# On-chip RoPE tables in bf16, an exact rounding pass, and an earlier transpose copy in a transformer layer kernel

## The chip, the cores and the metric

The kernel runs on one Trainium2 chip, on all eight cores. Each core computes one of the eight batch elements on its own; no data passes between cores. The time is device microseconds of the slowest core. A core has TensorE (PE in the rows), VectorE (DVE), ScalarE (ACT), GpSimd (POOL) and SyncE (SP), each with its own instruction stream, and they meet at semaphores. DMAs are issued from the SP and POOL queues.

## The reference

One post-norm transformer layer. With x of 2048 x 1024 per core, 16 heads of 64, and an inner width of 4096:

```python
cos, sin = _rope_tables(S, dh, x.dtype)          # angle = t * 10000**(-2i/64)
q = _apply_rope(q, cos, sin); k = _apply_rope(k, cos, sin)
attn = softmax(causal(q @ k.T * dh**-0.5)); x = layernorm(x + (attn @ v) @ w_out)
def _act_quant(x):
    scale = 127.0 / clip(max(abs(x), axis=-1), 1e-05)
    return clip(round(x * scale), -128.0, 127.0) / scale
def _weight_quant(w):
    scale = 1.0 / clip(mean(abs(w)), 1e-05)
    return clip(round(w * scale), -1.0, 1.0) / scale
bit = lambda x, w: _act_quant(x) @ _weight_quant(w).T
x = layernorm(x + bit(silu(bit(x, w_gate)) * bit(x, w_up), w_down))
```

## The kernel before

Everything is written out by hand inside `build_program`: each `@block.engine` piece appends to that engine's stream, and counters (`te`, `ve`, `se` for TensorE, VectorE, ScalarE, and one per DMA stream) carry the order between engines. An engine runs its stream strictly in the order of the text. Line numbers are those of the profile of the kernel before.

**QKV stage.** SP loads the constants, the identity and two f32 RoPE tables `s_cos` and `s_sin` of 128 x 2048 (L179). GpSimd loads x transposed and the QKV weights, cast to bf16 (L185 to L190), 24 DMAs. TensorE waits for all of these and then makes 64 groups of 8 matmuls for q and k (L207) and 32 for v (L221), into four PSUM banks `p_qk`. Group gi may start when ScalarE has copied group gi - 4 (L236); the v groups are copied by VectorE (L255). **RoPE** follows on VectorE for 16 channel chunks: `s_tmpA = q * cos` (L282), `s_tmpB = swapped q * sin` (L283), and their sum back into q or k (L285). The half-swapped copy `s_swp` is made by four GpSimd DMAs per chunk (L268, L270). There is one `s_swp`, so the DMAs of a chunk wait for L283 of the chunk before.

**Attention, stages 2 and 3.** Scores, Exp on ScalarE, the product with v, then the softmax division. VectorE also sums the absolute weights (L465). TensorE starts only after the last RoPE sum.

**Stage 4, out-projection and first layer norm.** Per tile of 128 tokens (16 tiles): out-projection, residual, layer norm, quantisation on VectorE (L961 to L971), a transpose on TensorE (L885), a copy (L977) and a store. At the same time ScalarE turns 96 weight chunks into ternary values with two Sign passes each (L996, L1000), GpSimd loads the chunks (`t_wst`) and stores the results.

**Stage 6, the feed-forward stage.** Four supertiles j of four token tiles k. The stream of TensorE for supertile j is: 32 gate and up groups (L1528, L1542); the down-projection of supertile j - 1 (L1502), whose weights `h_td` GpSimd loads in 256 KB pieces through two buffers (L1456); then 32 groups of four transposes of the quantised activations (L1563) into four PSUM banks `p6t`. After the last supertile its own down-projection follows. VectorE's stream is made by `V(...)` calls in this order for one j:

- per gate/up group: product with the silu (L1269), abs-max (L1275, L1279), and at the end of each tile the scales (`qhead`);
- `qchunks(j, k)`: for each tile four chunks of 1024 columns, each `z = h*scale + 512` (L1181), a cast to int16 (L1185), a comparison (L1187) and the result into `s_hq` (L1191). `s_hq` has three buffers, so `qchunks` of a tile waits for the transposes of the tile three before;
- `evacs(j, lo, hi)`: copies of transposed groups, eight per tile, from PSUM (L1248);
- `osbatch`: the down-projection's result of supertile j - 1 out of PSUM (L1204), one half of the columns at a time; `chainA`, `chainB`: its layer norm (L1210 to L1240). ScalarE's share of that (L1332 to L1341) stands ahead of its silu for supertile j + 1 (L1326), and the first silu also waits for four small VectorE instructions per tile that follow `chainB` (L1255 to L1264).

```python
            qchunks(j, 0)
            if j >= 1:
                osbatch(j - 1, 0)
            qchunks(j, 1)
            qchunks(j, 2)
            evacs(j, 0, 8)
            qchunks(j, 3)
            evacs(j, 8, 16)
            if j >= 1:
                osbatch(j - 1, 1)
            evacs(j, 16, 24)
```

Of the kernel before, what the change touches and what calls it, by code (L numbers as in the profile page):

```python
# [15 lines left out]
S = 2048  # L16
# [43 lines left out]
def build_program(stop_phase=99, debug=(), max_pairs=None, dbg_mode=None):  # L60
# [10 lines left out]
    d_cos = nc.dram_tensor("cosf", [128, S], F32, kind="ExternalInput").ap()  # L71
    d_sin = nc.dram_tensor("sinf", [128, S], F32, kind="ExternalInput").ap()
# [20 lines left out]
    with es:  # L93
# [81 lines left out]
        @block.sync  # L175
        def _(sy):
            for dst, src in [(s_consts[:], d_consts), (s_ident[:], d_ident),
                             (s_cos[:], d_cos), (s_sin[:], d_sin)]:
                dS.dinc(sy.dma_start(out=dst, in_=src))  # L179
        ph0_sync = dS.n  # L180

# [93 lines left out]
        def _(v):  # L275
            for ci in range(16):
# [23 lines left out]
        ctrs = ([dS, dC2, dG, dO, dAor, dWo, dTst[0], dTst[1], dTst[2], dTst[3], dAcc[0], dAcc[1], dAcc[2], dAcc[3], dXql[0], dXql[1], dOut, te, ve, se, ge, tpA, thrV, thrT, ts2, tv2]  # L300
# [437 lines left out]
        s_u = mk(scF, "f_u", [128, D], BF16)  # L738
        s_xqtm = mk(scF, "f_xqtm", [128, D], BF16)
# [17 lines left out]
        VE_PER = 22  # L757
# [49 lines left out]
        def _(sy):  # L807
# [6 lines left out]
            for nt in range(NT):  # L814
# [4 lines left out]
                sy.wait_ge(ve.h, ve4_0 + nt * VE_PER + 22)  # L819
# [33 lines left out]
        def _(t):  # L853
# [10 lines left out]
            for kind, nt in sched:  # L864
# [28 lines left out]
        def _(v):  # L893
# [23 lines left out]
            for nt in range(NT):  # L917
# [53 lines left out]
                ve.inc(v.scalar_tensor_tensor(s_xqtm[:], s_r1[:], -512.0, s_u[:],  # L971
# [107 lines left out]
        s_hq = [mk(scH, f"h_hq{i}", [128, INNER], BF16) for i in range(3)]  # L1079
# [29 lines left out]
        def hqb(j, k):  # L1109
            return s_hq[(j * NTS + k) % 3]  # L1110
# [35 lines left out]
        def V(key, fn, waits=(), drain=False):  # L1146
            ve_ops.append((key, fn, waits, drain))
# [104 lines left out]
        for j in range(NSUP):  # L1252
# [350 lines left out]
def _host_constants():  # L1603
    cons = np.tile(np.array(CONST_VALS, dtype=np.float32), (128, 1))
    ident = np.eye(128, dtype=ml_dtypes.bfloat16)
    inv_freq = (1.0 / (10000.0 ** (np.arange(0, DH, 2, dtype=np.float32) / DH))).astype(np.float32)
    t = np.arange(S, dtype=np.float32)
    freqs = t[None, :] * inv_freq[:, None]
    cos32 = np.cos(freqs).astype(np.float32)
    sin32 = np.sin(freqs).astype(np.float32)  # L1610
    cosf = np.tile(cos32, (4, 1))
    sinf = np.concatenate([-sin32, sin32, -sin32, sin32], axis=0)
# [9 lines left out]
    return cons, ident, np.ascontiguousarray(cosf), np.ascontiguousarray(sinf), masks, sel2, ones1  # L1622
# [24 lines left out]
```

## Time and profile before

| What | us |
|---|---|
| Median of two runs (2793.39 and 2806.57) | 2799.98 |
| The profiled execution's own time | 2794.13 |
| Its span, slowest core (core 2; the others from 2779.5) | 2792.5 |
| PE busy, in the span | 1581.5 |
| DVE busy | 1179.1 |
| ACT busy | 746.0 |

The span runs from the first to the last instruction of a core; 1.6 us lie around it. Busy times are sums over a stream and do not say what an engine waited for; a row of a timeline has that in square brackets at its end, as the idle time of the engine before the instruction and the instruction that ended it. An instruction that follows another without such a bracket waited for nothing but its own engine.

### The profile page before, as it was taken

To read this page: it belongs to the slowest core of one execution; us is meant where nothing else is said; L and a number is where in the kernel's file an instruction comes from. 1 tells how busy PE (TensorE), PEld (TensorE's weight loads), DVE (VectorE), ACT (ScalarE), POOL (GpSimd) and SP (SyncE) were. 2 spreads that over 40 slices of the span, in tenths; PEclk is the share of its full clock that TensorE was granted. 3 is DMA by queue.
4 is the path that set the end of the run, shared out by engine and by line. 5 is a ranking of instruction groups with operands and counts; after the bars stand their busy time and mean duration, and the time that the engine had idled before them with its cause. 6 is when DMAs were issued, how large, how long until landed. Compare 5 with 4: busy or idle time off the path is not lost.

```text
span 2792.5 us, 23090 instructions; the slowest of 8 cores (2779.5 to 2792.5 us)
## 1 busy us (share of the span) xinstructions
PE 1581.5 (57%) x6237; PEld 646.6 (23%) x6348; DVE 1179.1 (42%) x1887; ACT 746.0 (27%) x1177; POOL 430.7 (15%) x684
## 2 busy tenths in 40 slices
PE   0895029999999562111111029359655964696463
PEld 0342003223333121000000014134223422342221
DVE  0005543333334423332233414774476457545733
ACT  0320016666566204334444411001002200210000
POOL 1000211111111012333333410000110011002121
PEclk9997558888888656555555569679987998799897
DMA  9000223333322128999999974314422432332132
GB/s 169 19 1 23 59 70 94 96 109 95 95 95 96 49 62 186 194 177 209 199 217 224 229 185 154 96 36 145 136 68 83 153 120 67 108 127 76 59 122 98
DMA packets 166288, 321.12 MB, mean 115 GB/s; under 512 B 29827, under 2 KB 99718, under 8 KB 165894
## 3 DMA queue, kind: packets, MB, share of 16 engines
q0 software_dynamic: 71168, 216.31, 33.0%
q1 hardware_dynamic: 94998, 103.34, 11.6%
q8 instruction: 58, 0.95, 0.1%
q14 instruction: 64, 0.52, 0.1%
HBM read 250.13 MB, written 71.30 MB: 115 GB/s over the span
## 4 chain that ended last, share of the span: by engine, by line
PE 43%; DMA 25%; DVE 11%; issue 7%; ACT 7%; another core or an unknown queue 3%; DVEq 3%; POOL 2%; ACTq 0%; SPq 0%; POOLq 0%
DMA h_td<-ternd 7%; PE p6a L1528 7%; PE p6a L1542 7%; PE p_av L441 6%; PE p_sc L424 5%; PE p6a L1502 5%; DMA t_wst<-wuT 5%; DMA t_wst<-wgT 5%; DMA t_wst<-wdT 4%; PE p_qk L207 4%; ACT a_E L452 3%; PE p_sc L431 3%; PE p_qk L221 2%; PE p_R L684 2%
## 5 line engine op out<-in xcount | busy, mean ns | idle before, releaser
L452 ACT ACTIVATE a_E<-p_sc 128x512 bf16<-128x512 f32 x640 | 333.5, 627 | 196.1 <-PE p_sc L424 85.5
L424 PE MATMUL p_sc<-a_q,a_k 64*128 64x512 bf16 x640 | 241.8, 417 | 190.1 <-DMA e_sel<-sel 152.6
L1502 PE MATMUL p6a<-h_td,h_hqT 128*128 128x512 bf16 x1003 | 262.0, 406 | 150.9 <-DMA h_td<-ternd 138.4
L1528 PE MATMUL p6a<-h_tg,h_xql 128*128 128x512 bf16 x998 | 247.2, 388 | 91.5 <-DMA h_tu<-ternu 47.7
L885 PE MATMUL p_tr<-c_ident,f_xqtm 128*128 128x128 bf16 x128 | 16.2, 306 | 449.4 <-DVE f_xqtm L971 449.4
L1542 PE MATMUL p6a<-h_tu,h_xql 128*128 128x512 bf16 x1007 | 241.8, 381 | 0.9
L1456 POOL DMA_DIRECT2D h_td<-ternd x128 | 92.3, 722 | 909.1 <-PE p6a L1502 888.2
L1326 ACT ACTIVATE h_sg<-p6a,h_sc 128x512 bf16<-128x512 f32 x128 | 88.1, 688 | 426.2 <-PE p6a L1528 329.2
L465 DVE TENSOR_REDUCE t_msum<-t_wst 128x1 f32<-128x1024 f32 x96 | 116.1, 1219 | 189.2 <-DMA t_wst<-wdT 66.2
L1269 DVE TENSOR_TENSOR h_h<-h_sg,p6a 128x512 f32<-128x512 bf16 x128 | 87.9, 686 | 246.8 <-PE p6a L1542 193.3
L441 PE MATMUL p_av<-a_E,a_v 128*65 128x512 bf16 x640 | 188.2, 448 | 2.9 <-ACT a_E L452 2.9
L996 ACT ACTIVATE t_ta<-t_wst,p_thr 128x1024 bf16<-128x1024 f32 x96 | 110.1, 1147 | 283.3 <-DMA t_wst<-wuT 103.2
L1502 PEld LDWEIGHTS p6a<-h_td,h_hqT 128*128 128x128 bf16 x1024 | 98.0, 103 | 313.3 <-issue 232.9
L207 PE MATMUL p_qk<-a_xfm,a_wqk 128*128 128x512 bf16 x502 | 113.1, 386 | 77.5 <-DMA a_wv<-wqkv 77.0
L1528 PEld LDWEIGHTS p6a<-h_tg,h_xql 128*128 128x128 bf16 x1024 | 101.6, 100 | 215.1 <-issue 99.4
L1332 ACT ACTIVATE h_sg<-h_os 128x512 bf16<-128x512 f32 x16 | 10.1, 631 | 519.9 <-DVE h_os L1213 519.9
L424 PEld LDWEIGHTS p_sc<-a_q,a_k 64*128 64x128 bf16 x640 | 56.9, 95 | 354.6 <-issue 343.2
L1563 PE MATMUL p6t<-c_ident,h_hq 128*128 128x128 bf16 x512 | 50.4, 273 | 146.4 <-DVE h_hqT L1248 123.7
L930 DVE TENSOR_SCALAR f_st<-f_st,c_consts 128x1 f32<-128x1 f32 x16 | 4.4, 273 | 303.9 <-ACT f_tr L1007 303.9
L1542 PEld LDWEIGHTS p6a<-h_tu,h_xql 128*128 128x128 bf16 x1024 | 101.0, 99 | 123.3 <-issue 4.4
L885 PEld LDWEIGHTS p_tr<-c_ident,f_xqtm 128*128 128x128 bf16 x128 | 12.4, 137 | 456.4 <-issue 456.4
L255 DVE CAST a_v<-p_qk 128x512 bf16<-128x512 f32 x32 | 22.2, 694 | 222.1 <-PE p_qk L221 221.1
(132 smaller groups left out, 2141.8 us busy)
## 6 DMA issues: line engine op xcount, KB each, us to landing
t_wst<-wgT POOLq DMA_DIRECT2D x64, 512.0 KB, 7.3
t_wst<-wuT POOLq DMA_DIRECT2D x64, 512.0 KB, 6.4
t_wst<-wdT POOLq DMA_DIRECT2D x64, 512.0 KB, 5.6
h_td<-ternd POOLq DMA_DIRECT2D x128, 256.0 KB, 3.2
h_tg<-terng SPq DMA_DIRECT2D x32, 1024.0 KB, 6.3
h_tu<-ternu SPq DMA_DIRECT2D x32, 1024.0 KB, 8.7
f_xt<-x SPq DMA_DIRECT2D x16, 512.0 KB, 10.3
y1s<-f_y1n SPq DMA_DIRECT2D x16, 512.0 KB, 6.1
```

The source lines that it names most:

```text
L207: mm = t.matmul(pb[:], s_wqk[:, kc * 2048 + sl * 128: kc * 2048 + (sl + 1) * 128], s_xfm[:, kc * S + ntile * 512: kc * S + (ntile + 1) * 512],
L424: mm = t.matmul(pb[:], s_k[hp * 64: hp * 64 + 64, ch * S + kc * 128: ch * S + (kc + 1) * 128], s_q[hp * 64: hp * 64 + 64, ch * S + j * 512 ...
L441: mm = t.matmul(pv[:], s_v[:, vbase: vbase + 65], s_E[:, kc * 512:(kc + 1) * 512], start=(kc == 0), stop=(kc == nkc[(h, j)] - 1))
L452: se.inc(s.activation(s_E[:, kc * 512:(kc + 1) * 512], p_sc[kc % 4][:], AF.Exp, bias=-CSTAB, scale=0.125))
L465: tpA.inc(v.tensor_reduce(s_msum[:, i6:i6 + 1], s_wst[i6 % 3][:], AXX, ALU.add, apply_absolute_value=True))
L996: ts2.inc(s.activation(s_ta[i6 % 4][:], s_wst[(NWCH + i6) % 3][:], AF.Sign, bias=s_thr[:, 4 + mi6:5 + mi6], scale=1.0))
L1269: V(("hTT", j, gi), lambda v, j=j, gi=gi, o=o, k=k: v.tensor_tensor(s_h[k][:, o * 512:(o + 1) * 512], s_sg[gi % 2][:], p_a[1 if gi % 2 == ...
L1326: SEO(("silu", j, gi), lambda s, j=j, gi=gi, k=k: s.activation(s_sg[gi % 2][:], p_a[0 if gi % 2 == 0 else 2][:], AF.Silu, scale=sc2c(j, k, ...
L1456: dTd[dn % 2].dinc(g.dma_start(out=outap, in_=inap))
L1502: mm = t.matmul(p_a[k][:], s_hqT[k][:, kc * 128:(kc + 1) * 128], s_td[dn % 2][:, kk * 512:(kk + 1) * 512], start=(g2 == 0 and kk == 0), st ...
L1528: mm = t.matmul(pg[:], s_xql[j % 2][:, kc * 512 + k * 128:kc * 512 + (k + 1) * 128], s_tg[gs % 2][:, kc * 512:(kc + 1) * 512], start=(kc = ...
L1542: mm = t.matmul(pu[:], s_xql[j % 2][:, kc * 512 + k * 128:kc * 512 + (k + 1) * 128], s_tu[gs % 2][:, kc * 512:(kc + 1) * 512], start=(kc = ...
```

## The change

Three edits.

1. **RoPE tables on the chip.** The two table loads go. SP loads `s_ifr` (per-partition frequency in two parts, and a sign) and then, in four pieces of 128 x 512, the token index into `s_gm`; each piece after the first waits until VectorE has finished the piece before (`c * 26`). VectorE makes the angle, reduces it to one turn with a rounding by int16, and clamps it; ScalarE takes the sine; VectorE puts on the sign. The same again, shifted by a quarter turn, for the cosine: 26 VectorE and two ScalarE instructions per piece, ahead of everything else in both streams. `s_cos` and `s_sin` are now bf16.
2. **A second comparison in both quantisations.** `(z - 0.5 >= i)` is joined by `(z + 0.5 >= i)` and the two are added: two more VectorE instructions per tile in stage 4 (128 x 1024) and per chunk in stage 6 (128 x 1024).
3. **Stage 6 buffers and order.** `s_hq` has two buffers in place of three, and `evacs(j, 0, 8)` and `evacs(j, 8, 16)` each stand one `qchunks` earlier.

```diff
+        s_cos = mk(scA, "a_cos", [128, S], BF16)
+        s_sin = mk(scA, "a_sin", [128, S], BF16)
...
+            sy.wait_ge(dS.h, ph0_sync)
+            for c in range(4):
+                if c >= 1:
+                    sy.wait_ge(tbv.h, c * 26)
+                dS.dinc(sy.dma_start(out=s_gm[:],
+                                     in_=d_t128[:, c * 512:(c + 1) * 512]))
...
+                v.wait_ge(dS.h, dS_tch[c])
...
+                    if br == 0:
+                        tb_sin[c] = tbv.n
+                        v.wait_ge(tbs.h, 2 * c + 1)
+                        v.drain()
+                        tbv.inc(v.tensor_scalar(s_sin[:, sl], s_sin[:, sl],
+                                                s_ifr[:, 2:3], CC(0.0),
+                                                ALU.mult, ALU.add))
+                    else:
+                        tb_cos[c] = tbv.n
+                        v.wait_ge(tbs.h, 2 * c + 2)
...
+                s.wait_ge(tbv.h, tb_sin[c])
+                tbs.inc(s.activation(s_sin[:, sl], s_gs[:], AF.Sin))
+                s.drain()
+                s.wait_ge(tbv.h, tb_cos[c])
+                tbs.inc(s.activation(s_cos[:, sl], s_gs[:], AF.Sin))
...
-        s_hq = [mk(scH, f"h_hq{i}", [128, INNER], BF16) for i in range(3)]
+        s_u3 = mk(scH, "h_u3", [128, 1024], BF16)
+        s_hq = [mk(scH, f"h_hq{i}", [128, INNER], BF16) for i in range(2)]
...
-                if c == 0 and gt >= 3:
-                    pj, pk = divmod(gt - 3, NTS)
+                if c == 0 and gt >= 2:
+                    pj, pk = divmod(gt - 2, NTS)
...
+                V(None, lambda v: v.scalar_tensor_tensor(
+                    s_u3[:], s_z2[:], 0.5, s_i2[:], ALU.add, ALU.is_ge),
+                    drain=True)
+                V(None, lambda v: v.tensor_tensor(
+                    s_u2[:], s_u2[:], s_u3[:], ALU.add), drain=True)
...
             qchunks(j, 1)
+            evacs(j, 0, 8)
             qchunks(j, 2)
-            evacs(j, 0, 8)
+            evacs(j, 8, 16)
             qchunks(j, 3)
-            evacs(j, 8, 16)
```

VectorE's stream began with the ones column of v (`a_v`) and the copies of the v groups:

```order
L240 UNCONDITIONAL_BRANCH
L245 MEMSET a_v 128x16 x16
L246 NO_OP
L255 CAST a_v<-p_qk 128x8x64 x32
L274 UNCONDITIONAL_BRANCH
```

It now begins with the table work of the first piece (`a_gm` is the loaded token index, `a_gs` the angle, `a_gt` and `a_gi` the rounded turn):

```order
L221 TENSOR_SCALAR a_ga<-a_gm,a_ifr,c_consts 128x512
L224 TENSOR_SCALAR a_gt<-a_gm,a_ifr,c_consts 128x512
L228 TENSOR_TENSOR a_ga<-a_ga,a_gt 128x512
L232 TENSOR_SCALAR a_gs<-a_ga,c_consts 128x512
L238 TENSOR_SCALAR a_gm<-a_gs,c_consts 128x512
L241 CAST a_gi<-a_gm 128x512
L243 CAST a_gt<-a_gi 128x512
L245 SCALAR_TENSOR_TENSOR a_gu<-a_gm,a_gt 128x512
L249 SCALAR_TENSOR_TENSOR a_gt<-a_gt,a_gu 128x512
```

These nine and 17 more stand four times over ahead of what the stream began with. ScalarE's stream, which began with the 64 copies out of `p_qk`, now begins with eight sines:

```order
L284 ACTIVATE a_sin<-a_gs 128x512
L287 ACTIVATE a_cos<-a_gs 128x512
L284 ACTIVATE a_sin<-a_gs 128x512
L287 ACTIVATE a_cos<-a_gs 128x512
L284 ACTIVATE a_sin<-a_gs 128x512
L287 ACTIVATE a_cos<-a_gs 128x512
L284 ACTIVATE a_sin<-a_gs 128x512
L287 ACTIVATE a_cos<-a_gs 128x512
L338 UNCONDITIONAL_BRANCH
L345 ACTIVATE a_q<-p_qk 128x512 x32
```

The copies are the same and stand behind the sines. In stage 6, VectorE, supertile 1, where it goes from the last chunk of tile 3 (`h_h3`, quantised into `h_hq1`) to the transposed copies of tile 1 (`h_hqT1`) in the kernel before:

```order
L1181 TENSOR_SCALAR h_z2<-h_h3,h_sc2,c_consts 128x1024
L1185 CAST h_i2<-h_z2 128x1024
L1187 SCALAR_TENSOR_TENSOR h_u2<-h_z2,h_i2 128x1024
L1191 SCALAR_TENSOR_TENSOR h_hq1<-h_i2,h_u2 128x1024
L1248 COPY h_hqT1<-p6t0 128x512
L1248 COPY h_hqT1<-p6t1 128x512
```

And the same place now, from the last two copies of tile 1 to tile 3's first chunk:

```order
L1373 COPY h_hqT1<-p6t2 128x512
L1373 COPY h_hqT1<-p6t3 128x512
L1301 TENSOR_SCALAR h_z2<-h_h3,h_sc2,c_consts 128x1024
L1305 CAST h_i2<-h_z2 128x1024
L1307 SCALAR_TENSOR_TENSOR h_u2<-h_z2,h_i2 128x1024
L1310 SCALAR_TENSOR_TENSOR h_u3<-h_z2,h_i2 128x1024
L1313 TENSOR_TENSOR h_u2<-h_u2,h_u3 128x1024
L1316 SCALAR_TENSOR_TENSOR h_hq1<-h_i2,h_u2 128x1024
```

A chunk has six instructions in place of four, and all of tile 3's chunks stand behind the copies of tile 1. In the same way all of tile 2's chunks stand behind the copies of tile 0.

## Rows read from the trace of the kernel before

**Rows 1.** Chain of waits in order of time, whole run: start, us, what.

```profile
0.00 76.86 another core or an unknown queue
...
1638.89 17.31 DMA h_tu<-ternu
```

**Rows 2.** DMA queues, 0 to 80 us: packets, MB, share.

```profile
q1 hardware_dynamic: 576, 2.14, 9.0%
```

**Rows 3.** Timeline, VectorE, RoPE stage: start, us, what, idle before.

```profile
256.16 2.29 DVE L282 TENSOR_TENSOR a_tmpA<-a_q,a_cos 128x2048 bf16<-128x2048 bf16 x1 [3.62 <-DMA a_swp<-a_q]
258.37 2.28 DVE L283 TENSOR_TENSOR a_tmpB<-a_swp,a_sin 128x2048 bf16<-128x2048 bf16 x1
260.74 1.22 DVE L285 TENSOR_TENSOR a_q<-a_tmpA,a_tmpB 128x2048 bf16<-128x2048 bf16 x1
265.61 2.29 DVE L282 TENSOR_TENSOR a_tmpA<-a_q,a_cos 128x2048 bf16<-128x2048 bf16 x1 [3.64 <-DMA a_swp<-a_q]
```

**Rows 4.** Group of VectorE instructions, out-projection stage: busy, mean, idle before.

```profile
L930 DVE TENSOR_SCALAR f_st<-f_st,c_consts 128x1 f32<-128x1 f32 x16 | 4.4, 273 | 303.9 <-ACT f_tr L1007 303.9
```

**Rows 5.** Timeline, TensorE, feed-forward stage, supertiles 0 and 1.

```profile
1826.43 3.57 PE L1563 MATMUL p6t<-c_ident,h_hq 128*128 128x128 bf16 x32 [33.09 <-DVE h_hqT L1248]
...
2093.74 3.38 PE L1563 MATMUL p6t<-c_ident,h_hq 128*128 128x128 bf16 x32 [17.26 <-DVE h_hqT L1248]
...
2139.39 3.57 PE L1528 MATMUL p6a<-h_tg,h_xql 128*128 128x512 bf16 x8 [20.66 <-ACT h_sg L1326]
```

**Rows 6.** Timeline, VectorE, feed-forward stage, supertile 1.

```profile
2073.20 2.74 DVE L1248 COPY h_hqT<-p6t 128x512 bf16<-128x512 bf16 x8 [14.53 <-PE p6t L1563]
2076.04 0.81 DVE L1181 TENSOR_SCALAR h_z<-h_h,h_sc,c_consts 128x1024 f32<-128x1024 f32 x1
...
2080.37 0.81 DVE L1181 TENSOR_SCALAR h_z<-h_h,h_sc,c_consts 128x1024 f32<-128x1024 f32 x1
...
2093.18 2.96 DVE L1248 COPY h_hqT<-p6t 128x512 bf16<-128x512 bf16 x8
```

**Rows 7.** Waits of VectorE, 1770 to 2790 us: total, times, longest.

```profile
DVE h_os L1204 <- PE p6a L1502: 165.1, 5, 50.7
```

**Rows 8.** Groups of VectorE instructions, whole run, shapes apart.

```profile
L1187 DVE SCALAR_TENSOR_TENSOR h_u<-h_z,h_i 128x1024 bf16<-128x1024 f32 x64 | 78.4, 1225 | 5.9
...
L1181 DVE TENSOR_SCALAR h_z<-h_h,h_sc,c_consts 128x1024 f32<-128x1024 f32 x64 | 52.1, 814 | 6.5 <-issue 0.4
...
L1185 DVE CAST h_i<-h_z 128x1024 int16<-128x1024 f32 x64 | 45.3, 708 | 6.5 <-issue 0.9
...
L922 DVE TENSOR_TENSOR f_y<-f_xt,p_o 128x512 f32<-128x512 f32 x32 | 20.4, 680 | 4.7 <-PE p_o L872 4.7
...
L285 DVE TENSOR_TENSOR a_q<-a_tmpA,a_tmpB 128x2048 bf16<-128x2048 bf16 x8 | 9.8, 1225 | 0.7
...
L1156 DVE TENSOR_SCALAR h_st<-h_st,c_consts 128x1 f32<-128x1 f32 x16 | 4.4, 273 | 1.5
```

**Rows 9.** DMA issues, whole run: size, median us from issue to landing.

```profile
h_td<-ternd POOLq DMA_DIRECT2D x128, 256.0 KB, 3.2
...
f_xt<-x SPq DMA_DIRECT2D x16, 512.0 KB, 10.3
...
xqs<-f_xqst SPq DMA_DIRECT2D x16, 256.0 KB, 8.7
```

**Rows 10.** Timeline, ScalarE, first copies of the QKV stage.

```profile
81.94 0.60 ACT L236 ACTIVATE a_q<-p_qk 128x512 bf16<-128x512 f32 x1
...
88.79 0.60 ACT L236 ACTIVATE a_q<-p_qk 128x512 bf16<-128x512 f32 x1 [1.13 <-PE p_qk L207]
```

**Rows 11.** Timeline, GpSimd, DMA issues at the start and in stage 4.

```profile
13.71 0.73 POOL L190 DMA_DIRECT2D a_wv<-wqkv  x1
...
1601.56 0.55 POOL L781 DMA_DIRECT2D ternd<-t_ta  x1 [5.31 <-ACT t_ta L996]
...
1603.64 1.25 POOL L781 DMA_DIRECT2D ternd<-t_ta  x1
```

More of the change, by code:

```diff
@@ L176, in _ @@
         def _(sy):
-            for dst, src in [(s_consts[:], d_consts), (s_ident[:], d_ident),
-                             (s_cos[:], d_cos), (s_sin[:], d_sin)]:
+            for dst, src in [(s_consts[:], d_consts), (s_ident[:], d_ident)]:
                 dS.dinc(sy.dma_start(out=dst, in_=src))
+            dS.dinc(sy.dma_start(out=s_ifr0[:], in_=d_ifrq))
         ph0_sync = dS.n
+        s_ga = mk(scA, "a_ga", [128, 512])
+        s_gt = mk(scA, "a_gt", [128, 512])
+        s_gm = mk(scA, "a_gm", [128, 512])
@@ L182, in _ @@
+        tbv_end = tbv.n
+        @block.scalar
+        def _(s):
+            for c in range(4):
+                sl = slice(c * 512, (c + 1) * 512)
+                s.wait_ge(tbv.h, tb_sin[c])
[3 more added lines that the diff above has]
+                tbs.inc(s.activation(s_cos[:, sl], s_gs[:], AF.Sin))
+                s.drain()
+        tbs_end = tbs.n
         @block.gpsimd
@@ L275, in _ @@
         def _(v):
+            v.wait_ge(tbs.h, tbs_end)
+            v.drain()
             for ci in range(16):
@@ L970, in _ @@
                 v.drain()
-                ve.inc(v.scalar_tensor_tensor(s_xqtm[:], s_r1[:], -512.0, s_u[:],
+                ve.inc(v.scalar_tensor_tensor(s_u3q[:], s_z[:], 0.5, s_r1[:],
+                                              ALU.add, ALU.is_ge))
+                v.drain()
+                ve.inc(v.tensor_tensor(s_u[:], s_u[:], s_u3q[:], ALU.add))
+                v.drain()
+                ve.inc(v.scalar_tensor_tensor(s_xqtm[:], s_r1[:], -513.0, s_u[:],
                                               ALU.add, ALU.add))
@@ L1109, in hqb @@
         def hqb(j, k):
-            return s_hq[(j * NTS + k) % 3]
+            return s_hq[(j * NTS + k) % 2]
         te_all6 = {}
@@ L1605, in _host_constants @@
     ident = np.eye(128, dtype=ml_dtypes.bfloat16)
[L1606 to L1612, printed above, removed]
+    if64 = 1.0 / (10000.0 ** (np.arange(0, DH, 2, dtype=np.float64) / DH))
+    if64t = np.tile(if64, 4)
+    hi = if64t.astype(np.float32)
+    lo = (if64t - hi.astype(np.float64)).astype(np.float32)
+    sgn = np.concatenate([-np.ones(32), np.ones(32), -np.ones(32),
+                          np.ones(32)]).astype(np.float32)
+    ifrq = np.stack([hi, lo, sgn, np.zeros(128, np.float32)],
+                    axis=1).astype(np.float32)
+    t128 = np.tile(np.arange(S, dtype=np.float64), (128, 1)).astype(np.float32)
     kl = np.arange(128)[:, None]
```

100 lines of the change are left out of this document (86 added, 14 removed).

## The prediction

> **What bounds the kernel now.** I read the chain of waits in order of time first, to find which engine ends each stage, then the timelines of the engines that the change touches, and last the groups by form for the prices.
>
> At the start nothing computes for 77 us: the chain's first piece is the loading [rows 1]. TensorE then runs its 96 groups without a gap. Next comes RoPE, which is VectorE's alone, since attention waits for its last sum. Its cycle is read off two starts of L282: 265.61 - 256.16 = 9.45 us per chunk [rows 3]. In it stand 2.29 and 2.28 us for the two products, and then the path from the end of L283 to the next L282, about 4.95 us, in which the swap DMAs run; the sum L285 lies beside them.
>
> In stage 4 VectorE is no bound: of each tile it spends 303.9 / 16 = 19 us idle before L930, where ScalarE comes late because its Square stands behind the Sign passes [rows 4]. The stage ends with the weight stream, and the chain goes on through the first weight loads of stage 6 [rows 1].
>
> In stage 6 the question is who is late after each down-projection. TensorE waits 33.09 us for VectorE's first copy in supertile 0, and in supertile 1 it waits 17.26 us inside the transposes and 20.66 us before the third gate group [rows 5]. VectorE waited 14.53 us for the first transpose of supertile 1, then ran on without a gap through tile 3's chunks and the copies [rows 6]. So once the down-projection is over VectorE's stream is the path, down to the small instructions that release the silu. Before that it has time to spare: it waits 165.1 us in five waits for the down-projection [rows 7].
>
> **The change, part by part.** The sum is made on the profiled execution's own 2794.1 us, 5.9 below the median of the runs shown.
>
> *RoPE in bf16.* L282 and L283 have one f32 operand and take 2.29 and 2.28 us. L285, all bf16 and of the same shape, takes 1.225 us [rows 8]. With bf16 tables the two products become instructions of that kind. Each chunk saves 2.29 + 2.28 - 2 x 1.225 = 2.12 us, and the swap path behind L283 stays as long as it was. 16 x 2.12 = 34 us off the path. If the operand type does nothing, 0.
>
> *Tables at the start.* VectorE was idle here, so the 26 instructions per piece cost nothing by themselves; the question is when ScalarE gets to its first PSUM copy, because TensorE's fifth group waits for it. Per piece there are 13 tensor_scalar, 5 tensor_tensor, 4 scalar_tensor_tensor and 4 casts on 128 x 512. A tensor_scalar takes 814 ns on 1024 columns and 273 on one, so half way, 543. A tensor_tensor on 512 f32 columns takes 680. A scalar_tensor_tensor takes 1225 on 1024 columns and no row has it on 512; half of 1225 is 612, the tensor_tensor beside it 680, and I take 690. A cast takes 708 on 1024, and about 430 with the tensor_scalar's slope of 0.53 ns per column [rows 8]. Sum: 7.06 + 3.40 + 2.76 + 1.72 = 14.9 us. The gap between two instructions of a quantisation chunk is (4.33 - 0.81 - 0.71 - 1.225 - 1.225) / 4 = 0.09 us, from the two starts of L1181 [rows 6]; 26 x 0.09 = 2.3. Two sines by turns with VectorE: no row shows a sine, the nearest is ScalarE's copy of the same shape, 0.60 us [rows 10]; with hand-offs I take 0.85 each. One piece is 18.9 us.
>
> The loads of `s_gm` add to that. They stand in line with the 24 weight loads, and between pieces nothing hides them, since the buffer is free only when its piece is done. No row has this transfer under this load. The nearest are 256 KB in 3.2 us on an idle machine, 256 KB in 8.7 us and 512 KB in 10.3 us in the crowded stage 4 [rows 9]. I take 6.5 us with the issue for pieces 0, 1 and 2 and 3 for the last, whose load falls after the weights have landed. The constants must be in before: 5.5 us. ScalarE is then free at 5.5 + 6.5 + 4 x 18.9 + 6.5 + 6.5 + 3 = 103.6 us, and the first copy is done at 104.3. Before, the fifth group's copy started at 88.79 us, so its matmuls (8, 1.73 us) started at 87.0 [rows 10]. The delay is 104.3 - 87.0 = 17 us, and all later groups keep it. With loads of 3 us throughout it is 7; with 10.8 us for all four it is 32; with constants late too, 39.
>
> The tables' own loads shrink from 2.14 MB, 9.0% of 80 us or 7.2 us of all the DMA engines, to about half [rows 2]. TensorE may start 3.6 us earlier, but the fifth group does not, so this gives nothing now; if the tables were done in time it would be the term, -3.6. So the start has -3.6 and +39 as its ends.
>
> *Stage 4.* Two instructions per tile, 1.225 + 0.69 + 0.18 = 2.1 us, fall in 19 us of idle time. Cost 0; without that cover 16 x 2.1 = 34 us. The last tile is quantised behind six further Sign pairs as well, so the end of the stage doesn't move.
>
> *Stage 6, the second comparison.* It is the same form as L1187, 1.225 us. The bf16 sum on 1024 columns is half the columns of L285; with a fixed part of 0.14 us (2 x 680 - 1225 ns) that is 0.69, rounded up [rows 8]. With two gaps of 0.09 a chunk grows by 2.1 us, from 4.33 to 6.43, and a tile's four by 8.4, from 17.3 to 25.7. In supertile 0 there is no down-projection to hide them: 4 x 8.4 = 33.6 us on the path. In supertiles 1 to 3, tiles 0 and 1 hide under the down-projection (14.53 us were free there [rows 6], and tile 2 leaves), and tile 3's 8.4 us are on the path.
>
> *Stage 6, the order.* The copies of tile 0 wait for transposes that TensorE runs only after the down-projection. Before, tile 2 was quantised ahead of that wait; the copies now stand in front of it, and the smaller `s_hq` would force it anyway. Behind the waiting copy are queued all of tiles 2 and 3, and behind those the rest. So tile 2's 25.7 us come after the down-projection too. Supertiles 1 to 3: 3 x (25.7 + 8.4) = 102.3 us. The last one delays the final down-projection in the same way. In supertile 0 the order moves nothing, since the copies have no other wait.
>
> Stage 6 is 33.6 + 102.3 = 136 us. If the bf16 sum took 1.225 us, 24 more chunks' and 16 chunks' 0.53 us would add 21; if VectorE's stream had some slack there that the rows hide, less, and 59 if tile 2 stayed hidden.
>
> **A rule weighed.** GpSimd's DMA issues got longer beside VectorE's work: L781 takes 0.55 us as a rule and 1.25 us at 1603.64, when VectorE is in stage 4's casts; at the start the last of the 24 issues ends at 14.4 us [rows 11]. The Trainium skill, "SBUF — State Buffer", section "SBUF: two separate sides", says why: a tensor_scalar or cast in a two-port mode locks GpSimd out of the port through which it writes descriptors, so DMAs issued there starve. This trace agrees as to the issue (0.55 against 1.25). By that rule the table work would slow the weight loads. VectorE's first piece starts at about 12 us, when 2.4 us of issuing are left, so by the rows it is at most 3 us on loads that take until 77. Were it to last as long as the loading, it would be a rival, below.
>
> **The sum.** 2794.1 - 34 + 17 + 0 + 136 = 2913. The runs' median stands 5.9 above the profiled time; I add half of it: 2916 us.
>
> **Rivals.**
> 1. *The tables are done in time*, by short loads and overlapping gaps: the start gives -3.6 in place of +17, 2895. For it: VectorE is quite idle. Against it: 75.6 us of serial work alone, counted from 12, end at 87.6, past the fifth group's 87.0, and the loads come on top.
> 2. *A crowded start.* Each piece's load takes 10.8 us and the constants are late: +39, 2938. For it: the DMA queues are full until 70 us. The starving of GpSimd by the whole table work goes in here: if the weight loads stretched by 20 us, TensorE would start at 97 and the fifth group at 107, so +20, little more than forecast.
> 3. *The bf16 forms don't run at L285's rate*: no gain in RoPE (+34) and the sum at 1.225 (+21), 2971. L285 stands against it.
> 4. *Not slower: tile 2's chunks keep their cover.* If TensorE reached tile 0's transposes before the down-projection ended VectorE would never be late with tile 2, and only 33.6 + 3 x 8.4 = 59 us remain in stage 6: 2794 - 34 - 3.6 + 59 = 2815 with the tables in time, 2836 without. It decides from the point where that first copy is released 25.7 us, tile 2's length, ahead of the down-projection's end. Against it: TensorE's stream has all of the down-projection ahead of these transposes, and the wait for them was 14.53 us [rows 6].
>
> **How the numbers follow.** The forecast 0.70, rivals 1 and 2 0.10 each, rival 3 0.05, rival 4 0.05. The range 2884 to 2946 takes in the start's ends but for its corner and the noise of the runs. A measurement here tells about 2%, 56 us, from no change. All cases but rival 4 are slower by more: slower 0.93, same 0.05, faster 0.02 for what I have not seen.
>
> **What would show it.** In the trace after: L393 and L394 at 1.2 us and a RoPE cycle of 7.3 us; the eighth sine ending near 103 us and TensorE idle for about 20 us after four groups; chunks of 6.4 us in stage 6; after each down-projection two tiles of chunks behind the first copies, 51 us, with TensorE waiting 26 us twice where it waited 17 once; L930's idle time down by 2 us a tile. Wrong would be a transposed copy of tile 0 that doesn't wait, a chunk sum at another length, or a RoPE cycle that stays at 9.4.

## The result

The changed kernel takes 2934.49 us (median of 11 runs) against 2804.74 (10 runs), a ratio of 1.046, with 1.0437 to 1.0484 as its 95% interval: slower by 4.6%, where 2916 us, range 2884 to 2946, was forecast. The profiled execution took 2925.67 us, 131.5 more than the one before. Its page is that of core 5:

```profile
span 2924.0 us, 23780 instructions; the slowest of 8 cores (2909.0 to 2924.0 us)
...
PE 1598.4 (55%) x6348; PEld 648.6 (22%) x6348; DVE 1357.3 (46%) x2151; ACT 751.2 (26%) x1186; POOL 429.9 (15%) x684
```

VectorE is busy for 178 us more (1357.3 against 1179.1), and the time rose by 131: part of the added work was hidden, and part of the added time is waiting and no work.

The page before was core 2's. To compare like with like, I took the same stages on core 5 in both traces, where the span rose from 2791.4 to 2924.0:

| Stage, core 5 | Before | After | Difference |
|---|---|---|---|
| start to VectorE's last copy of v | 243.7 | 274.5 | +30.8 |
| from there to the load of the masks (RoPE) | 147.6 | 113.9 | -33.7 |
| to the first score matmul | 3.7 | 5.3 | +1.7 |
| to the first gate matmul (attention, stage 4) | 1250.2 | 1249.6 | -0.6 |
| feed-forward stage to the end | 1146.3 | 1280.7 | +134.5 |

Over the eight cores, each against itself, the start grew by 28.4 to 33.3 us (30.8 in the mean), RoPE fell by 33.4 to 33.8 (33.6), and the feed-forward stage grew by 131.4 to 139.8 (136.3). Attention and stage 4 changed by -15.4 to +2.3, -7.2 in the mean, so core 5's -0.6 is not typical there.

**The start.** In the chain of waits the table pieces appear as four loads (start, us, what) behind that of the frequencies, with VectorE's and ScalarE's work on each piece between them:

```profile
1.99 6.92 DMA a_ifr<-ifrq
8.98 9.34 DMA a_gm<-t
...
37.90 7.92 DMA a_gm<-t
...
63.71 6.94 DMA a_gm<-t
...
88.54 2.80 DMA a_gm<-t
```

ScalarE's timeline, which answers to [rows 10], has the first sine at 29.02, the eighth at 109.61, and the copies behind it:

```profile
27.72 1.28 ACT L284 ACT_TABLE_LOAD   x1 [27.72 <-DVE a_gs L264]
29.02 0.63 ACT L284 ACTIVATE a_sin<-a_gs 128x512 bf16<-128x512 f32 x1
...
109.61 0.63 ACT L287 ACTIVATE a_cos<-a_gs 128x512 bf16<-128x512 f32 x1 [7.87 <-DVE a_gs L264]
110.36 1.28 ACT L345 ACT_TABLE_LOAD   x1
111.66 2.06 ACT L345 ACTIVATE a_q<-p_qk 128x512 bf16<-128x512 f32 x4
```

Four copies in a row without a bracket are the four PSUM banks that had been full since 79.7 us. TensorE's timeline shows the hole:

```profile
71.30 8.39 PE L316 MATMUL p_qk<-a_xfm,a_wqk 128*128 128x512 bf16 x32 [71.30 <-DMA a_wv<-wqkv]
112.40 3.15 PE L316 MATMUL p_qk<-a_xfm,a_wqk 128*128 128x512 bf16 x7 [32.71 <-ACT a_q L345]
```

Seven matmuls in 3.15 us is over 0.4 each, where 0.216 is usual. The stretches (columns: us, PE, PEld, DVE, ACT and POOL busy, granted clock, DMA share, GB/s) have the reason in the granted clock:

```profile
71.30:74.00 2.70, 2.70 (x7) 0.98 (x8) 2.33 (x6) 0.00 (x0) 0.00 (x0) 1.00 0.00 0
74.00:80.00 6.00, 5.69 (x27) 2.35 (x24) 5.22 (x9) 0.00 (x0) 0.00 (x0) 1.00 0.00 0
80.00:112.00 32.00, 0.00 (x0) 0.00 (x0) 22.54 (x54) 4.14 (x6) 0.00 (x0) 0.57 0.02 8
112.40:116.00 3.60, 3.60 (x9) 1.28 (x10) 0.00 (x0) 1.32 (x3) 1.66 (x4) 0.50 0.16 36
116.00:120.00 4.00, 4.00 (x14) 1.56 (x13) 0.00 (x0) 1.19 (x2) 0.32 (x1) 0.70 0.39 98
120.00:274.40 154.40, 154.36 (x716) 69.76 (x713) 21.52 (x31) 34.63 (x58) 0.00 (x0) 1.00 0.00 1
```

It reads 1.00 (2.4 GHz) up to the end of the fourth group, fell while TensorE idled, and stood at 0.50 (1.2 GHz) when it resumed. For the first row the reading does not fit the work: its seven matmuls took 0.39 us each, the rate of the row with 0.50 (0.40), and only those after 74 us took 0.21. So TensorE ran its first matmuls at the half rate too. The kernel before did the same, on core 5:

```profile
76.30:79.10 2.80, 2.77 (x7) 1.01 (x8) 0.00 (x0) 0.00 (x0) 0.00 (x0) 1.00 0.00 0
79.10:84.00 4.90, 4.90 (x24) 2.25 (x23) 0.00 (x0) 2.97 (x4) 0.00 (x0) 1.00 0.00 0
```

What the change adds is a second such stretch, behind the hole.

**RoPE.** VectorE's timeline, as [rows 3], now with all three instructions at 1.23 us and a cycle of 289.88 - 282.63 = 7.25 us:

```profile
282.63 1.23 DVE L393 TENSOR_TENSOR a_tmpA<-a_q,a_cos 128x2048 bf16<-128x2048 bf16 x1 [3.23 <-DMA a_swp<-a_q]
283.77 1.22 DVE L394 TENSOR_TENSOR a_tmpB<-a_swp,a_sin 128x2048 bf16<-128x2048 bf16 x1
285.08 1.23 DVE L396 TENSOR_TENSOR a_q<-a_tmpA,a_tmpB 128x2048 bf16<-128x2048 bf16 x1
289.88 1.22 DVE L393 TENSOR_TENSOR a_tmpA<-a_q,a_cos 128x2048 bf16<-128x2048 bf16 x1 [3.57 <-DMA a_swp<-a_q]
```

**Stage 6.** The two new instructions among VectorE's groups (busy, mean ns, idle before), and L1044, which answers to [rows 4]:

```profile
L1310 DVE SCALAR_TENSOR_TENSOR h_u<-h_z,h_i 128x1024 bf16<-128x1024 f32 x64 | 78.4, 1225 | 5.9
...
L1313 DVE TENSOR_TENSOR h_u<-h_u 128x1024 bf16<-128x1024 bf16 x64 | 44.3, 692 | 5.9
...
L1044 DVE TENSOR_SCALAR f_st<-f_st,c_consts 128x1 f32<-128x1 f32 x16 | 4.4, 273 | 263.0 <-ACT f_tr L1126 263.0
```

VectorE's timeline at supertile 1, as [rows 6]:

```profile
2098.93 2.74 DVE L1373 COPY h_hqT<-p6t 128x512 bf16<-128x512 bf16 x8 [23.16 <-PE p6t L1688]
2101.77 0.81 DVE L1301 TENSOR_SCALAR h_z<-h_h,h_sc,c_consts 128x1024 f32<-128x1024 f32 x1
...
2108.20 0.81 DVE L1301 TENSOR_SCALAR h_z<-h_h,h_sc,c_consts 128x1024 f32<-128x1024 f32 x1
...
2127.31 2.96 DVE L1373 COPY h_hqT<-p6t 128x512 bf16<-128x512 bf16 x8
```

A chunk is 6.43 us, and tile 2's four stand between the copies of tiles 0 and 1. VectorE now idles 23.16 us before the first copy, where it idled 14.53, and is late afterwards. TensorE's first row below is from supertile 0, where a wait follows each tile (24 to 25 us) in place of 33.09 and 16.61. The others, as [rows 5], are supertile 1, where it waits for the copies of two tiles, 25.67 and 27.90 us, where it had one such wait, of 17.26:

```profile
1813.86 3.57 PE L1688 MATMUL p6t<-c_ident,h_hq 128*128 128x128 bf16 x32 [24.20 <-DVE h_hqT L1373]
...
2127.88 3.57 PE L1688 MATMUL p6t<-c_ident,h_hq 128*128 128x128 bf16 x32 [25.67 <-DVE h_hqT L1373]
2159.35 3.57 PE L1688 MATMUL p6t<-c_ident,h_hq 128*128 128x128 bf16 x32 [27.90 <-DVE h_hqT L1373]
...
2199.31 3.57 PE L1653 MATMUL p6a<-h_tg,h_xql 128*128 128x512 bf16 x8 [20.93 <-ACT h_sg L1451]
```

The last wait, for the silu behind the layer norm, is the same as before (20.66).

### The profile page after: what moved, and what is told of

The parts are those of the page before. It is cut to its first block, busy times and chain, and to the rows that moved or that the text cites. A ratio compares the mean times of both kernels' runs of the same rounds, so it can differ in the third digit from the quotient of the medians.

```text
span 2924.0 us, 23780 instructions; the slowest of 8 cores (2909.0 to 2924.0 us)
## 1 busy us (share of the span) xinstructions
PE 1598.4 (55%) x6348; PEld 648.6 (22%) x6348; DVE 1357.3 (46%) x2151; ACT 751.2 (26%) x1186; POOL 429.9 (15%) x684
## 4 chain that ended last, share of the span: by engine, by line
PE 41%; DMA 26%; DVE 16%; issue 7%; ACT 6%; DVEq 3%; POOL 2%; ACTq 0%; SPq 0%; POOLq 0%
DMA h_td<-ternd 7%; PE p6a L1653 7%; PE p6a L1667 6%; PE p_sc L537 6%; PE p_av L554 6%; DMA t_wst<-wuT 5%; PE p6a L1627 5%; DMA t_wst<-wgT 5%; DMA t_wst<-wdT 4%; PE p_qk L316 4%; PE p_sc L544 3%; ACT a_E L565 2%; PE p_qk L330 2%; PE p_R L797 2%; DVE h_u L1307 2%
## 5 line engine op out<-in xcount | busy, mean ns | idle before, releaser
L316 PE MATMUL p_qk<-a_xfm,a_wqk 128*128 128x512 bf16 x512 | 115.1, 389 | 104.0 <-DMA a_wv<-wqkv 71.3
L1044 DVE TENSOR_SCALAR f_st<-f_st,c_consts 128x1 f32<-128x1 f32 x16 | 4.4, 273 | 263.0 <-ACT f_tr L1126 263.0
L544 PE MATMUL p_sc<-a_masks,c_ident 128*128 128x512 bf16 x256 | 119.7, 468 | 0.0
```

The lines of the kernel that those rows point to most:

```text
L316: mm = t.matmul(pb[:], s_wqk[:, kc * 2048 + sl * 128: kc * 2048 + (sl + 1) * 128], s_xfm[:, kc * S + ntile * 512: kc * S + (ntile + 1) * 512],
L544: mm = t.matmul(pb[:], s_ident[:], s_masks[:, r * 512:(r + 1) * 512], start=False, stop=True)
```

## The experiments

Each ran on one chip beside runs of the kernel before; ratios are to those. 1% is 28 us. "The changed kernel" stands at 1.046.

**1. Tables from DRAM in bf16.**

```diff
-            dS.dinc(sy.dma_start(out=s_ifr0[:], in_=d_ifrq))
+            dS.dinc(sy.dma_start(out=s_cos[:], in_=d_cos))
+            dS.dinc(sy.dma_start(out=s_sin[:], in_=d_sin))
...
-                dS.dinc(sy.dma_start(out=s_gm[:],
-                                     in_=d_t128[:, c * 512:(c + 1) * 512]))
...
-                tbs.inc(s.activation(s_sin[:, sl], s_gs[:], AF.Sin))
...
```

VectorE's 104 and ScalarE's 8 table instructions and the four loads of pieces are gone; the tables come in bf16, [128, S], as two inputs.

> The changed kernel, but with the two tables loaded from DRAM as bf16 (0.5 MB each) and none of the table work on VectorE and ScalarE. My account: the wait of TensorE for ScalarE's first copy goes (the fifth group starts near 82 us instead of 112.4) and so do some 3 us of slow clock after it; everything behind moves up by 33 us, to about 2901 us against 2934 for the changed kernel, while the RoPE cycle stays at 7.3 us. Rival, that the late start is not passed on (a later stage waits for something else): no change, 2934. Rival, that the table work slowed the weight loads: TensorE's first matmul would come earlier than 71.3 us.

Measured: 2891.63 us, ratio 1.0329 [1.0276, 1.0381], 1.3% or 37 us below the changed kernel. TensorE starts at 72.17 us and runs its 96 groups without a gap; the first score comes at 358.2 us instead of 393.7 on core 5, 35 us earlier (36 in the mean of the cores), where 33 had been expected. The late start was passed on whole. The first matmul came no earlier than the 71.3 us of the changed kernel, so the table work had not slowed the weight loads.

**2. The same work, in another place of ScalarE's stream.**

```diff
-            for c in range(4):
-                sl = slice(c * 512, (c + 1) * 512)
-                s.wait_ge(tbv.h, tb_sin[c])
-                tbs.inc(s.activation(s_sin[:, sl], s_gs[:], AF.Sin))
...
+            for i in range(4):
+                _sine(s, i)
+        SINE_AT = {5: 4, 11: 5, 18: 6, 24: 7}
...
                                     p_qk[gi % 4][:], AF.Copy))
+                if gi in SINE_AT:
+                    _sine(s, SINE_AT[gi])
```

`_sine(s, i)` is the sine number i with its wait. Four of the eight stay ahead of the copies, and the others follow the copies of groups 5, 11, 18 and 24.

> The changed kernel with all its table work kept, but pieces 2 and 3's four sines stand among ScalarE's PSUM copies (behind copies 5, 11, 18 and 24) instead of ahead of all of them. If only the order on ScalarE makes the start late, TensorE is not held after four groups and the time falls by about 30 us, to 2904, although VectorE and ScalarE do the same work; each sine costs up to two table loads of 1.28 us, which the 1.1 us of idle time per copy and the four banks take up. Rival, that the amount of table work is what counts: about 2934.

Measured: 2893.36 us, ratio 1.0329 [1.0282, 1.0377], the same as without any table work; the first score comes at 359.4 us in the mean of the cores, against 359.1 in run 1. ScalarE's timeline has a sine between two copies:

```profile
83.18 0.60 ACT L348 ACTIVATE a_q<-p_qk 128x512 bf16<-128x512 f32 x1 [1.13 <-PE p_qk L319]
83.67 0.62 ACT L283 ACTIVATE a_sin<-a_gs 128x512 bf16<-128x512 f32 x1
84.90 0.60 ACT L348 ACTIVATE a_q<-p_qk 128x512 bf16<-128x512 f32 x1 [0.61 <-PE p_qk L319]
```

So in this order the 104 VectorE and 8 ScalarE instructions cost nothing that the times show. The four sines ahead of the copies end at 64.7 us, before TensorE's first matmul; it is the other four, which wait for pieces 2 and 3, that cost 37 us when they too stand ahead of all copies. I had expected two table loads around each sine. There was one before the first sine and one before the first copy, and none for the sines between copies: once the second table was in, both functions ran from it.

**3. The old order in stage 6.**

```diff
-        s_u3 = mk(scH, "h_u3", [128, 1024], BF16)
-        s_hq = [mk(scH, f"h_hq{i}", [128, INNER], BF16) for i in range(2)]
+        s_hq = [mk(scH, f"h_hq{i}", [128, INNER], BF16) for i in range(3)]
...
-                    s_u3[:], s_z2[:], 0.5, s_i2[:], ALU.add, ALU.is_ge),
+                    hqb(j, k)[:, cols], s_z2[:], 0.5, s_i2[:], ALU.add, ALU.is_ge),
...
             qchunks(j, 1)
-            evacs(j, 0, 8)
             qchunks(j, 2)
-            evacs(j, 8, 16)
+            evacs(j, 0, 8)
             qchunks(j, 3)
+            evacs(j, 8, 16)
```

(Each tile again waits for the transposes of the tile three before; that line is not shown. SBUF has no room for a third row buffer beside `s_u3`, so the second comparison is kept in the chunk's own destination.)

> The changed kernel with the feed-forward stage's order of before (tile 2's chunks ahead of the first transposed copies) and three buffers for the quantised rows; the second comparison stays, its result kept in the buffer that the chunk will fill. My account: tile 2's chunks are again under the down-projection in supertiles 1 to 3, 3 x 25.7 = 77 us less, 2857. Rival, that VectorE's stream is as long in either order and the order gives nothing: 2934.

Measured: 2856.67 us, ratio 1.0197 [1.0153, 1.0241], 2.6% or 74 us below. TensorE waits once for a tile again, after a short wait in front:

```profile
2103.15 3.57 PE L1688 MATMUL p6t<-c_ident,h_hq 128*128 128x128 bf16 x32 [6.02 <-DVE h_hqT L1373]
2132.11 3.57 PE L1688 MATMUL p6t<-c_ident,h_hq 128*128 128x128 bf16 x32 [25.39 <-DVE h_hqT L1373]
```

The 6.02 us are new: the cover was not quite long enough. The second half of a down-projection lasts some 51 us here, and two tiles of six-instruction chunks with the four copies out of PSUM take 54. The transpose stages are 52.1, 49.2 and 48.6 us long against 71.2 with the new order, not 45.5, which is what 71.2 - 25.7 would be. The traces give the order less than the 74 us of the ratios, which are good to some 14 us: stage 6 is 68 us shorter in the mean of the cores, 65 of it in these three stages, where 77 had been expected.

**4. No second comparison in stage 6.** That part of the rounding is left out.

```diff
-                V(None, lambda v: v.scalar_tensor_tensor(
-                    s_u3[:], s_z2[:], 0.5, s_i2[:], ALU.add, ALU.is_ge),
-                    drain=True)
-                V(None, lambda v: v.tensor_tensor(
-                    s_u2[:], s_u2[:], s_u3[:], ALU.add), drain=True)
...
-                                           -513.0, s_u2[:], ALU.add,
+                                           -512.0, s_u2[:], ALU.add,
```

> The changed kernel without the second comparison and its sum in the feed-forward stage (that part of the rounding is left out), the new order kept. My account: 2.1 us less per chunk, 16 chunks in supertile 0 and 8 on the path in each of the others, 40 x 2.1 = 84 us less, 2850. Rival, that only tile 3's chunks count behind the down-projection: 28 x 2.1 = 59 us less, 2875.

Measured: 2840.13 us, ratio 1.0140 [1.0099, 1.0182], 3.2% or 90 us below, on the side of 84 and not of 59 (in the traces stage 6 is 88 us shorter in the mean of the cores). VectorE's timeline has chunks of 68.02 - 63.69 = 4.33 us and both tiles still behind the copies:

```profile
2060.66 2.94 DVE L1367 COPY h_hqT<-p6t 128x512 bf16<-128x512 bf16 x8 [33.74 <-PE p6t L1682]
2063.69 0.81 DVE L1300 TENSOR_SCALAR h_z<-h_h,h_sc,c_consts 128x1024 f32<-128x1024 f32 x1
...
2068.02 0.81 DVE L1300 TENSOR_SCALAR h_z<-h_h,h_sc,c_consts 128x1024 f32<-128x1024 f32 x1
...
2080.83 2.96 DVE L1367 COPY h_hqT<-p6t 128x512 bf16<-128x512 bf16 x8
```

A transpose stage is 54.4 to 54.8 us, 71.2 less two tiles of 8.4.

**5. No second comparison in stage 4.** That part of the rounding is left out.

```diff
-                ve.inc(v.scalar_tensor_tensor(s_u3q[:], s_z[:], 0.5, s_r1[:],
-                                              ALU.add, ALU.is_ge))
...
-                ve.inc(v.tensor_tensor(s_u[:], s_u[:], s_u3q[:], ALU.add))
...
-                ve.inc(v.scalar_tensor_tensor(s_xqtm[:], s_r1[:], -513.0, s_u[:],
+                ve.inc(v.scalar_tensor_tensor(s_xqtm[:], s_r1[:], -512.0, s_u[:],
```

> The changed kernel without the second comparison and its sum in stage 4 (that part of the rounding is left out). My account: the 2.1 us per tile lie in VectorE's idle time before L1044, so no change: 2934, within 7 us, and L1044's idle time per tile rises from 16.4 us to about 18.5. Rival, that stage 4's chain runs over VectorE: up to 34 us less, 2900.

Measured: 2926.32 us, ratio 1.0492 [1.0454, 1.0530], whose interval overlaps that of the changed kernel: no change. The idle time in front of the statistics takes up what was left out. On core 5 it goes from 263.0 to 296.5 us, the expected 2.1 us a tile; on core 7, this page's, from 264.4 to:

```profile
L1043 DVE TENSOR_SCALAR f_st<-f_st,c_consts 128x1 f32<-128x1 f32 x16 | 4.4, 273 | 309.7 <-ACT f_tr L1120 309.7
```

**6. No reloads between the table pieces.**

```diff
-                if c >= 1:
-                    sy.wait_ge(tbv.h, c * 26)
-                dS.dinc(sy.dma_start(out=s_gm[:],
-                                     in_=d_t128[:, c * 512:(c + 1) * 512]))
+            dS.dinc(sy.dma_start(out=s_g0, in_=d_t128[:, 0:512]))
...
+                tbv.inc(v.tensor_scalar(s_gm[:], s_g0, CC(512.0 * c),
+                                        CC(0.0), ALU.add, ALU.add))
```

The positions 0 to 511 are loaded once, and each piece begins with an addition of 512 c.

> The changed kernel, but only the first piece of the token index is loaded; pieces 1 to 3 are made from it by one more VectorE instruction each (0.55 us), so that no piece waits for a load. My account: the waits of 8.1, 7.2 and 3.0 us between pieces go and about 4 x 0.64 us come, the eighth sine ends near 94 us instead of 110.2, the fifth group starts 16 us earlier, at about 96, and the time is 2918. Rival, that the table work itself, not its loads, makes the start late: under 5 us less.

Measured: 2917.07 us, ratio 1.0438 [1.0407, 1.0470]. The time alone can't tell this from the changed kernel, but the trace can. TensorE's timeline, against 112.40 and 32.71 us:

```profile
69.50 9.74 PE L317 MATMUL p_qk<-a_xfm,a_wqk 128*128 128x512 bf16 x32 [69.50 <-DMA a_wv<-wqkv]
99.74 30.48 PE L317 MATMUL p_qk<-a_xfm,a_wqk 128*128 128x512 bf16 x127 [20.50 <-ACT a_q L346]
```

This page is core 2's. Against core 2 of the changed kernel (113.15 and 394.8 us) the fifth group is 13.4 us earlier, of 16 expected, and the first score, at 382.3 us, 12.5 earlier. The idle time between pieces was a part of the start's delay; the serial work is the larger part. The clock had fallen in this shorter hole as well:

```profile
99.70:105.00 5.30, 5.26 (x13) 1.90 (x14) 0.00 (x0) 1.97 (x4) 1.98 (x4) 0.50 0.35 88
```

**7. The kernel before, with bf16 tables from DRAM alone.**

```diff
-        s_cos = mk(scA, "a_cos", [128, S])
-        s_sin = mk(scA, "a_sin", [128, S])
+        s_cos = mk(scA, "a_cos", [128, S], BF16)
+        s_sin = mk(scA, "a_sin", [128, S], BF16)
```

> The kernel before with bf16 tables from DRAM and nothing else. My account: RoPE 34 us shorter, the first matmul up to 5 us earlier, so 2804 - 36 = about 2768, ratio 0.987. Rival, that attention's start waits for something other than RoPE: no change.

Measured: 2756.12 us, ratio 0.9869 [0.9842, 0.9895]: the good half of the change by itself. The first score comes at 360.7 us, 36 before that of the same core, 0, in the kernel before: 34 are RoPE's, and the first matmul stands 5 us earlier.

**8. And the quantised rows written in place.** This asks for the opposite of the change's third edit: no tile behind the down-projection.

```diff
-            return s_hq[(j * NTS + k) % 3]
+            return s_h[k][:].bitcast(BF16)[:, 0:INNER]
...
             qchunks(j, 2)
-            evacs(j, 0, 8)
             qchunks(j, 3)
+            evacs(j, 0, 8)
             evacs(j, 8, 16)
```

> The kernel before with bf16 tables from DRAM, and in the feed-forward stage each tile's quantised rows written over the f32 rows they come from (the chunk's own columns are already read), so that no tile waits for a buffer and all four tiles are quantised ahead of the first transposed copies. My account: tile 3's 17.3 us move under the down-projection in supertiles 1 to 3, of which 14.5 us were free: 3 x 14.5 = 43 us less than with the bf16 tables alone, about 2725. Rival, that TensorE's side becomes late instead (transposes and copies by turns): half of that or less.

Measured: 2714.65 us, ratio 0.9718 [0.9688, 0.9749], 1.5% or 42 us below run 7. The transpose stages are 23.3, 25.1 and 23.4 us long, against 37.0, 37.4 and 37.3.

**9. And four buffers for the down-projection's weights.** Writing in place leaves room for them.

```diff
-        s_td = [mk(scH, f"h_td{i}", [128, 2 * 512], BF16) for i in range(2)]
+        s_td = [mk(scH, f"h_td{i}", [128, 2 * 512], BF16) for i in range(4)]
...
-                if dn >= 2:
-                    pdn = dn - 2
+                if dn >= 4:
+                    pdn = dn - 4
```

> The kernel of the run before (bf16 tables, quantised rows in place) with four buffers of down-projection weights instead of two. TensorE's 256 matmuls need 0.216 us each, 55 us, of the 100 to 110 us of a down-projection, and the rest are waits for the 256 KB loads. If two loads in flight are the limit, a down-projection falls to 60 to 70 us. The one after supertile 3 has nothing else behind it: 35 us less; in the others VectorE's four tiles (69 us and the 3 us of copies out of PSUM) become the limit, 20 to 30 us less each, in all 100 to 120 us, to about 2610. Rival, that the DMA engines or GpSimd's issuing (0.72 us each) set the rate: under 20 us less, 2700.

Measured: 2621.11 us, ratio 0.9356 [0.9289, 0.9424]. In the changed kernel, much as in the one before (138.4), TensorE's waits (total, times, longest) had

```profile
PE p6a L1627 <- DMA h_td<-ternd: 143.4, 91, 9.6
```

and here the loads account for 11.6 us. The loads themselves are no faster; the issues have (size, median us to landing)

```profile
h_td<-ternd POOLq DMA_DIRECT2D x128, 256.0 KB, 3.4
```

against 3.2 in [rows 9]. Down-projections take 72.0, 64.4, 59.9 and 63.0 us instead of 100 to 110, and the transpose stages grow to 42 to 45 us, since VectorE's four tiles no longer fit under them.

**10. Rounding in two instructions.** Run 7's kernel, with

```diff
+MAGIC = 12582912.0
...
                     v.tensor_scalar(s_z2[:], s_h[k][:, cols],
-                                    sc2c(j, k, "zq"), CC(512.0),
+                                    sc2c(j, k, "zq"), CC(MAGIC),
                                     ALU.mult, ALU.add),
...
-                V(None, lambda v: v.tensor_copy(s_i2[:], s_z2[:]),
-                    drain=True)
-                V(None, lambda v: v.scalar_tensor_tensor(
-                    s_u2[:], s_z2[:], -0.5, s_i2[:], ALU.add, ALU.is_ge),
-                    drain=True)
...
-                    v.scalar_tensor_tensor(hqb(j, k)[:, cols], s_i2[:],
-                                           -512.0, s_u2[:], ALU.add,
-                                           ALU.add), drain=True)
+                    v.tensor_scalar(hqb(j, k)[:, cols], s_z2[:],
+                                    CC(-MAGIC), CC(0.0),
+                                    ALU.add, ALU.add), drain=True)
```

The sum with 1.5 * 2^23 leaves no bits below one, so that the addition itself rounds to nearest.

> The kernel before with bf16 tables, and in the feed-forward stage each chunk rounded to the nearest integer by adding and subtracting 1.5 * 2**23 in f32: two tensor_scalar instructions (0.81 us each and a 0.09 us gap) in place of four instructions. A chunk takes 1.8 us instead of 4.33, 2.5 us less; 16 chunks in supertile 0 and 4 on the path in each of the other three, 28 x 2.5 = 70 us less than 2756 for the bf16 tables alone: 2686. If VectorE's quantisation is not what TensorE waits for there: no change.

Measured: 2685.20 us, ratio 0.9585 [0.9528, 0.9643], 2.8% or 80 us below run 7 by the ratios, 71 by the medians. The groups:

```profile
L1183 DVE TENSOR_SCALAR h_z<-h_h,h_sc,c_consts 128x1024 f32<-128x1024 f32 x64 | 52.1, 815 | 6.2
L1188 DVE TENSOR_SCALAR h_hq<-h_z,c_consts 128x1024 bf16<-128x1024 f32 x64 | 52.0, 813 | 6.5 <-issue 0.4
```

A chunk is 1.8 us. The transpose stage of supertile 0 fell from 62.8 to 32.6 us.

**11. Runs 9 and 10 together.**

> All of it together: bf16 tables from DRAM, two-instruction rounding, quantised rows in place, four weight buffers. VectorE's four tiles take 29 us and fit under a down-projection of 60 to 70 us, so both gains are kept whole: supertile 0 40 us less, each down-projection 35 to 45 us less, and no tile behind the down-projections: 2715 - 40 - 4 x 38 = about 2520. Rival, that the loads of the down-projection weights are limited by something other than the number of buffers: 2675.

Measured: 2526.10 us, ratio 0.9016 [0.8943, 0.9088], a tenth below the kernel before. The down-projections take 59.8 to 69.2 us and the transposes of supertiles 1 to 3 take 19.5 (32.4 in supertile 0, which has no down-projection ahead of it): VectorE is out of the way on both sides.

One thing was not tried: the old order with two row buffers. In that order tile 2's first chunk waits for tile 0's last transpose, and that transpose waits for copies that stand behind the chunk in VectorE's own stream. The reduction of the buffers and the new order belong together.

## Why the prediction was right, and where it was off

- **RoPE, -34 us.** Measured -33.7 on core 5, with all three instructions at 1.22 to 1.23 us and the cycle at 7.25. L285's row carried over to the other two instructions.
- **Stage 4, 0.** Right as to the comparison: run 5 shows no change, and the idle time of L1044 gives and takes. Attention and stage 4 together were 7.2 us shorter in the mean of the cores. The second comparison is not the reason, since run 5, without it, has the same length (1241.8 us in the mean, 1243.4 with it, 1250.5 before); the cause is open.
- **Stage 6, second comparison and order, +136.** Measured +134.5 on core 5 and +136.3 in the mean. The transpose stages of supertiles 1 to 3 went from 37.0, 37.4 and 37.1 us to 71.2, 71.6 and 71.3, which is the 34.1 of the sum each time. Run 4 isolates the comparison (84 expected, 90 measured by the ratios, 88 in the traces) and run 3 the order (77 expected, 74 by the ratios, 68 in the traces, so that this part was worth somewhat less than tile 2's whole length). They are parts of one sum, each taken with the other in place: run 3's gain has tile 2 at 25.7 us, run 4's has tile 2 behind the copies. That is why the two gains, 164 us by the ratios and 156 in the traces, are more than the 136 us of the stage.
- **Start, +17: this is the term that was mis-sized.** Measured +30.8 on core 5 and in the mean. By its own steps: the serial work was right, three pieces of 18.4 to 18.8 us for 18.9, and so were the three reloads, 7.4, 6.4 and 2.3 us for 6.5, 6.5 and 3. The constants landed at 8.9 and not at 5.5 us, and the first piece took 9.3 us instead of 6.5, while the weight loads were under way (the last piece's load, behind them, took 2.8). The sum knew nothing of ScalarE's function tables: one load of 1.28 us before the first sine and another before the first copy. Together that puts the fifth group at 112.4, not 104.3. Behind it came some 3 us of half clock after the hole, which the sum left out, though the kernel before ran its own first matmuls at that rate. Lastly the 87.0 us from which the delay was counted was core 2's, and core 5's fifth group had started at 84.8.
- **The rule weighed** (the Trainium skill, "SBUF — State Buffer", section "SBUF: two separate sides"). By it VectorE's table work would have slowed the loads that GpSimd issues. GpSimd's last issue at the start took 0.74 us, against 0.73 in [rows 11], and the weights had landed by 71.3 us, not later but 5 us earlier than on core 5 before (76.3). VectorE's first instruction came at 18.46 us, after the issuing, so the rule had nothing to act on here; no run tested it with VectorE busy during the issues.
- **Rivals.** The tables were not done in time (rival 1) and the start, 30.8 us, was between the forecast's 17 and rival 2's 39, nearer to the latter; the whole time, 2934, is nearer to rival 2's 2938 than to 2916 as well. Of rival 2's conditions, late constants came true (3.4 us) and loads of 10.8 us did not (9.3, 7.9, 6.9 and 2.8); the rest of the difference was in neither. So the account of the start was right in kind, and the range, not the forecast, covered its size. Rival 3 fell with the RoPE rows. Rival 4, tile 2 keeping its cover, fell with the 23.16 us wait in front of the first copy and tile 2's chunks behind it; runs 3 and 8 show how much that cover is worth.

## What to carry to other kernels

Work that is added to an idle engine is free only in the right place of every in-order stream that it touches: four sines of 0.63 us that wait for late work cost 37 us ahead of the PSUM copies, and nothing between them. Before buffers are traded for scratch space, look at which wait the stream will meet next: here a copy that waits for the end of a down-projection came in front of work that had been hidden under it, and cost some 22 to 25 us in each of three supertiles. When the profile shows an engine waiting after a stage that is itself full of short waits for a load, both can go: results written over their own inputs made the room for two more load buffers. Together with bf16 tables and a cheaper form of the rounding that took 10% off.

## What the runs showed of the hardware that I had not expected

- TensorE's granted clock was 0.50 when it resumed at 112.4 us after 32.7 us of idling, and on its way back still 0.70 on average between 116 and 120 us; that cost some 3 us. After 20.5 us of idling in run 6 it was at 0.50 too. At its first matmuls, after 71 us without work, the profile reads 1.00, but seven of them in 2.70 us have the rate of 0.50, so that reading can't be relied on.
- ScalarE loaded a table for its first sine and another for the first copy behind it (1.28 us each), but in run 2 sines after that copy needed none.
- Doubling the buffers of a 256 KB load whose landing takes 3.2 us left the landing at 3.4 to 3.5 us: two in flight had been the limit of that stream, not the DMA engines.
